# Five float32 projections of a vision tower as three products of rounded halves each

## The chip, the cores and the metric

The kernel runs on one core of one Trainium2 chip. The metric is the device time of one execution in microseconds; the time before is a median of three.

## What is computed

Sixteen images of 3 x 256 x 256 go through an edge filter, two attentions and a mixture of experts. Cut to what matters:

```python
gray = einsum('bchw,c->bhw', x, w)                      # then two 3x3 Scharr filters
h = abs(edges).sum(1) / 2                               # 256 x 256 per image
h = concat([cls_tok, h], 1)                             # 257 rows of 256
# attention 1: 16 heads of 16, window of 128, causal
qkv = layernorm(h) @ W_qkv                              # 256 -> 768     (q1, k1, v1)
h = h + attention(qkv) @ W_out                          # 256 -> 256     (out1)
# attention 2: 16 query heads, 4 key heads, rotary positions
y = layernorm(h)
qkv = rmsnorm(y, ln1) @ wqkv.T                          # 256 -> 384     (qkv2)
y = y + attention(rope(qkv)) @ wo.T                     # 256 -> 256     (out2)
# experts: softmax over 8 logits, the best 2, a gated MLP each, width 512
h = h + y + moe(rmsnorm(y, ln2))
```

All inputs and the output are float32. The class token sees only itself, so its row is the same for all images and is worked out once.

## The kernel before

All engines are programmed by hand: five instruction streams and semaphores between them, each stream strictly in the order in which it is written. Phase A works on the images, 256 rows of 256 as two tiles of 128 (`NT = 2`), the width as two halves of 128 (`KT = 2`). Phase M then runs 72 tiles of 128 expert rows, two in rotation.

The order of phase A is the same list for every engine. Each entry is a stage of one image, and `go_through` has each engine emit its own share of it. `run(before, now, then, others)` lays out one attention of one image: eight score pairs `s0..s7` (TensorE: masks and q k products; VectorE: their maxima, in `maxima`), eight turned score pairs `st0..st7` (ScalarE: exponentials), four `mt` (maxima turned into rows, which SyncE moves into the query stack `qst`) and four `pv` (products with the values). Between them it puts the stages of other images from tables: `FRONT` (norm1, tr_y1, q1, k1, v1), `MIDDLE` (o1, n1, tr_o1, out1, sum2, norm2, hn, tr_y2, qkv2, rope, qk2), `BACK` (second attention's end, router), `EDGES` (convolution and sum1), `IMAGE` (grey). A number in a table is a place: 2p stands ahead of `st` of pair p, 2p + 1 behind it. `FIRST` and `LAST` are the uneven ends, and `CLASS` holds the class token's stages.

A projection needs its rows turned. `tr` turns four 128 x 128 blocks into one PSUM bank, ScalarE copies the bank to the slot's `yT` (`take`, L825), and TensorE multiplies. `project_T` (L1036: q1, k1) has the weights as the stationary operand and `yT` as the moving one; `project` (L1046: v1, out1, out2) and `project_qkv2` (L1136) have `yT` stationary and the weights moving. All are float32. Two PSUM banks, 6 and 7, go round all these uses (`gbank`), and a bank is free again when its reader has added to `bank6_read` or `bank7_read`.

Other products work on rounded float32 (`F32R`) in parts already: a high part by a rounding copy on ScalarE, a low part by a difference on VectorE, then products of the parts. So the convolution (L1014), the scores (the query and key stacks hold the parts) and the experts (L1243). For q1 and k1 the results are split so as they leave PSUM (`high`, `lowpart`).

At the start all constants are loaded and every engine waits for all of them. VectorE then makes the filter bands and puts the columns of `w_qkv1` for queries and keys in another order (L1313, L1314). `class_scale` multiplies `w_qkv2` by the norm's weights.

## Time and profile before

| | |
|---|---|
| median of 3 runs | 1538.56 us (1534.1 to 1541.37) |
| profiled execution | 1530.15 us, span 1528.2 us, granted TensorE clock 0.955 |
| TensorE (PE) | 1319.9 us busy, 86% |
| VectorE (DVE) | 887.1 us, 58% |
| ScalarE (ACT) | 556.5 us, 36% |
| GpSimd (POOL) | 388.2 us, 25% |
| DMA | 151.92 MB, 99 GB/s |

The rows below show a start and a length in microseconds, the engine, the line of the kernel, the operation, the tile written and the tiles read, and the shape. Matmuls overlap in the pipeline, so the distance between two starts tells what one costs, and the recorded length does not. A bracket at the end of a row is the time for which the engine stood idle ahead of it and what ended that.

### The profile page before, as it was taken

To read this page: it belongs to the slowest core of one execution; us is meant where nothing else is said; L and a number is where in the kernel's file an instruction comes from. 1 tells how busy PE (TensorE), PEld (TensorE's weight loads), DVE (VectorE), ACT (ScalarE), POOL (GpSimd) and SP (SyncE) were. 2 spreads that over 40 slices of the span, in tenths; PEclk is the share of its full clock that TensorE was granted. 3 is DMA by queue.
4 is the path that set the end of the run, shared out by engine and by line. 5 is a ranking of instruction groups with operands and counts; after the bars stand their busy time and mean duration, and the time that the engine had idled before them with its cause. 6 is when DMAs were issued, how large, how long until landed. Compare 5 with 4: busy or idle time off the path is not lost.

```text
span 1528.2 us, 28948 instructions
## 1 busy us (share of the span) xinstructions
PE 1319.9 (86%) x9511; PEld 1064.5 (70%) x9512; DVE 887.1 (58%) x3141; ACT 556.5 (36%) x1001; POOL 388.2 (25%) x541
## 2 busy tenths in 40 slices
PE   0577799999999999999999998867279999999994
PEld 0465677778777777777778777655168888888883
DVE  4346577777777776776777776735823333333331
ACT  1133244444444444444444444434422222222221
POOL 6002022123123122122122122122423333333332
PEclk9799899999999999999999999977589999999997
DMA  3331524524534534444344344226333332222324
GB/s 125 84 99 43 153 68 127 157 73 121 156 86 122 143 99 122 119 118 126 104 129 130 90 112 120 62 68 215 127 100 52 50 51 49 49 49 49 49 49 131
DMA packets 74007, 151.92 MB, mean 99 GB/s; under 512 B 12315, under 2 KB 51916, under 8 KB 70252
## 3 DMA queue, kind: packets, MB, share of 16 engines
q1 hardware_dynamic: 60222, 131.77, 30.0%
q0 software_dynamic: 13680, 18.77, 7.1%
q8 instruction: 64, 1.05, 0.3%
q14 instruction: 41, 0.34, 0.1%
HBM read 96.99 MB, written 55.33 MB: 100 GB/s over the span
## 4 chain that ended last, share of the span: by engine, by line
PE 65%; DVE 9%; DMA 9%; SPq 5%; ACT 5%; issue 4%; POOL 2%; POOLq 0%; DVEq 0%; ACTq 0%
PE unit L1243 6%; PE bank L1243 6%; PE unit L1123 5%; DMA qst<-shift 4%; PE bank L1099 4%; PE bank L1046 4%; PE bank L1014 4%; PE bank L1036 4%; ACT prob L843 4%; PE unit L1258 4%; PE bank L1258 3%; PE unit L1124 3%; PE bank L1136 3%; DMA qd<-qhl 3%; SPq L551 3%
## 5 line engine op out<-in xcount | busy, mean ns | idle before, releaser
L843 ACT ACTIVATE prob<-unit 128x768 f32<-128x768 f32 x256 | 207.8, 812 | 203.0 <-PE unit L1126 196.1
L1124 PE MATMUL unit<-qst,kst 128*128 128x256 f32 x512 | 201.4, 422 | 0.0
L1123 PE MATMUL unit<-mask_t,identb 128*128 128x384 bf16 x512 | 172.9, 338 | 26.4 <-DMA qst<-shift 21.8
L1483 DVE TENSOR_REDUCE mx<-unit 128x2 f32<-128x512 f32 (+1 forms) x256 | 175.5, 685 | 3.5 <-PE unit L1072 2.5
L1072 PE MATMUL unit<-kst,qst 128*128 128x256 f32 (+1 forms) x512 | 159.6, 370 | 0.0
L1071 PE MATMUL unit<-mask_s,identb 128*128 128x256 bf16 (+1 forms) x512 | 138.7, 289 | 4.2 <-DVE mx L1483 3.7
L1478 DVE COPY scls<-bank 128x2 f32<-128x2 f32 x256 | 39.9, 156 | 149.9 <-PE bank L1065 148.1
L446 POOL TENSOR_TENSOR idle<-small 128x1 f32<-128x1 f32 x159 | 30.0, 189 | 376.7 <-DMA acc<-yo,orow 169.1
L1099 PE MATMUL bank<-prob,v 128*17 128x256 f32 (+1 forms) x2048 | 110.7, 335 | 13.0 <-ACT prob L843 6.3
L776 POOL DMA_INDIRECT acc<-yo,orow x72 | 112.6, 1564 | 12.1 <-issue 2.8
L1126 PE MATMUL unit<-qst,kst 128*128 128x128 f32 x512 | 115.1, 225 | 0.0
L1065 PE MATMUL bank<-kst,qst 128*128 128x130 f32 x512 | 110.0, 297 | 0.0
L1124 PEld LDWEIGHTS unit<-qst,kst 128*128 128x128 f32 x512 | 102.6, 200 | 7.1 <-issue 3.4
L1479 DVE TENSOR_REDUCE mx<-bank 128x2 f32<-128x260 f32 x256 | 107.1, 418 | 0.0
L1072 PEld LDWEIGHTS unit<-kst,qst 128*128 128x128 f32 x512 | 105.7, 206 | 0.0
L1243 PE MATMUL unit<-w13h,xT 128*128 x288 | 100.0, 408 | 1.0 <-DVE xT L1734 1.0
L1243 PE MATMUL bank<-w13h,xT 128*128 x288 | 99.2, 405 | 0.5 <-issue 0.2
L1126 PEld LDWEIGHTS unit<-qst,kst 128*128 128x128 f32 x512 | 99.2, 194 | 0.0
L1739 DVE TENSOR_TENSOR sg<-sg,unit 128x512 f32<-128x512 f32 x36 | 24.8, 688 | 119.7 <-ACT sg L927 119.7
L1739 DVE TENSOR_TENSOR sg<-sg,bank 128x512 f32<-128x512 f32 x36 | 24.8, 688 | 119.6 <-ACT sg L927 119.6
L825 ACT ACTIVATE shift<-bank 8x256 f32<-8x256 f32 x128 | 47.0, 367 | 124.6 <-PE bank L1082 124.6
L1099 PEld LDWEIGHTS bank<-prob,v 128*17 128x17 f32 x2048 | 47.5, 97 | 60.9 <-ACT prob L843 25.8
(271 smaller groups left out, 2984.8 us busy)
## 6 DMA issues: line engine op xcount, KB each, us to landing
qst<-qd SPq DMA_DIRECT2D x124, 256.0 KB
qd<-qhl SPq DMA_DIRECT2D x32, 512.0 KB, 2.9
kst<-kd SPq DMA_DIRECT2D x60, 258.0 KB, 5.5
xin<-in_x SPq DMA_DIRECT2D x32, 384.0 KB, 6.6
xt<-hs SPq DMA_DIRECT2D x72, 132.0 KB, 2.1
kd<-khl SPq DMA_DIRECT2D x16, 516.0 KB, 3.9
w13l<-in_w SPq DMA_DIRECT2D x8, 1024.0 KB, 8.4
kst<-kd SPq DMA_DIRECT2D x64, 64.5 KB, 2.9
```

Of the source, the lines that this page charges most:

```text
L776: pool.indirect_dma_start(out=acc, in_=yo[n][:], in_offset=None, compute_op=ALU.add, out_offset=bass.IndirectOffsetOnAxis(ap=orow[n][:, 0: ...
L843: act.activation(prob[p % 4][:], unit[1][:, :, 0:TC], ACT.Exp).then_inc(sem("exp"), 1)
L1065: ins = pe.matmul(near[:, u * QC:(u + 1) * QC], qst[held][:, n, 0:P], kst[held][:, key_place(n, a), 0:QC], start=False, stop=(u == 1))
L1071: pe.matmul(bank[u][:, skip:KC], identb[:], mask_s[:, a, QC + skip:SC], start=True, stop=False)
L1072: ins = pe.matmul(bank[u][:, skip:KC], qst[held][:, n, P:2 * P], kst[held][:, key_place(n, a), skip:KC], start=False, stop=True)
L1099: ins = pe.matmul(bank[5][32 * j:32 * j + HD + 1, c + t * P:c + 2 * P], z.v[a][:, t, h // rep], w[:, t * 2 * P:2 * P + t * P], start=(t == ...
L1123: pe.matmul(o[:, 0:TC], identb[:], mask_t[:, a], start=True, stop=False)
L1124: pe.matmul(o[:, 0:2 * P], kst[held][:, key_place(n, a), 2:P + 2], qst[held][:, n], start=False, stop=False)
L1126: ins = pe.matmul(o[:, 2 * P:TC], kst[held][:, key_place(n, a), P + 2:KC], qst[held][:, n, P:2 * P], start=False, stop=True)
L1243: ins = pe.matmul(bank[2 + 2 * n + half][:], xT[n][:, part, k * P:(k + 1) * P], w[:, bass.ds(e, 1), k, half * FFN:(half + 1) * FFN], start ...
L1479: dve.tensor_reduce(z.mx[:, 0, heads], near, AX.X, ALU.max).then_inc(sem("max"), 1)
L1483: dve.tensor_reduce(z.mx[:, 1, heads], far[:, :, skip:KC], AX.X, ALU.max).then_inc(sem("max"), 1)
```

## The change

The weights of five projections (q, k and v of the first attention, its output, and the second attention's q, k, v) are kept as a rounded high part and a rounded rest. The turned rows of these projections are split the same way as they leave PSUM: ScalarE writes `yT_high` (stage `tr_y1`, `tr_o1`, `tr_y2`, function `rows_high`), VectorE writes `yT_low` (new stages `ly1`, `lo1`, `ly2`, function `rows_low`) and it is VectorE that then frees the bank. Each float32 product becomes three: high by high, low weights by high rows, high weights by low rows (`levels`). The second output projection (`project_whole`) and the router stay float32. One `yT_high`, one `yT_low` and one `yT` serve both slots. The raw weights land in buffers that are used later for something else, two of them in two transfers each, and are split by the new stages `w_low`, `cls_scale` and `cls_low`; the new order of the columns comes with that. The class token's rows are not split, so its float32 products with these weights are made once with each part. The class token's residual is saved from `Z.res` in its own stage and no longer at the end of phase A. A gap in the memory plan keeps the experts' weights where they don't collide.

```diff
-        w_qkv1 = sb(A, "w_qkv1", [P, KT, 3 * D])
-        w_out1 = sb(A, "w_out1", [P, KT, D])
-        w_qkv2 = sb(A, "w_qkv2", [P, KT, 384])
+        w_qkv1 = [sb(A, f"w_qkv1{c}", [P, KT, 3 * D], F32R) for c in "hl"]
+        w_out1 = [sb(A, f"w_out1{c}", [P, KT, D], F32R) for c in "hl"]
+        w_qkv2 = [sb(A, f"w_qkv2{c}", [P, KT, 384], F32R) for c in "hl"]
+        yT_high = sb(A, "yT_high", [P, KT, 2 * P], F32R)
+        yT_low = sb(A, "yT_low", [P, KT, 2 * P], F32R)
...
+        yT = sb(A, "yT", [P, KT, 2 * P])
         late(slots[1])
+        for z in slots:
+            z.yT = yT
...
+        raw_qkv1 = [prob[2 + k][:].rearrange("p u c -> p (u c)") for k in range(KT)]
+        raw_out1 = slots[1].tmp
+        raw_qkv2 = [t[:].rearrange("p t d -> p (t d)")[:, 0:384] for t in (slots[1].y, slots[1].res)]
...
-        FRONT = {4: ["norm1", "tr_y1"], 6: ["q1", "lq1", "k1"], 9: ["lk1"], 15: ["v1"]}
-        MIDDLE = {2: ["o1", "n1"], 4: ["tr_o1"], 5: ["out1", "sum2"], 6: ["norm2"], 7: ["hn"], 8: ["tr_y2"],
-                  10: ["qkv2"], 13: ["rope"], 15: ["qk2", "low2"]}
+        FRONT = {4: ["norm1", "tr_y1"], 5: ["ly1"], 6: ["q1", "lq1", "k1"], 9: ["lk1"], 15: ["v1"]}
+        MIDDLE = {2: ["o1", "n1"], 4: ["tr_o1"], 5: ["lo1", "out1", "sum2"], 6: ["norm2"], 7: ["hn"], 8: ["tr_y2"],
+                  9: ["ly2"], 10: ["qkv2"], 13: ["rope"], 15: ["qk2", "low2"]}
...
-        LAST_MIDDLE = {0: ["o1"], 1: ["n1", "tr_o1"], 2: ["out1"], 3: ["sum2"], 4: ["norm2"], 5: ["hn"], 6: ["tr_y2"], 7: ["qkv2"],
+        LAST_MIDDLE = {0: ["o1"], 1: ["n1", "tr_o1"], 2: ["lo1", "out1"], 3: ["sum2"], 4: ["norm2"], 5: ["hn"], 6: ["tr_y2"], 7: ["ly2", "qkv2"],
...
+                       14: ["ly1"],
...
-        FIRST = ([(1, 0, x) for x in ("gray", "gray_h", "gray_l", "cls_norm", "conv0", "cls_turn", "conv1", "cls_qkv", "sum1", "norm1",
-                                      "cls_keys", "tr_y1", "q1", "lq1", "k1", "lk1", "queries0", "keys0", "v1", "cls_scale")]
+        FIRST = ([(1, 0, x) for x in ("gray", "gray_h", "gray_l", "cls_norm", "conv0", "cls_turn", "w_low", "conv1", "cls_qkv", "sum1", "norm1",
+                                      "cls_keys", "tr_y1", "ly1", "q1", "lq1", "k1", "lk1", "queries0", "keys0", "v1", "cls_scale", "cls_low")]
...
-                             (small[:], c_small), (ident[:], c_ident), (w_qkv1[:], wqkv1),
+                             (small[:], c_small), (ident[:], c_ident), *((raw_qkv1[k], wqkv1[:, k]) for k in range(KT)),
...
-            for dst, src in ((rope[:], c_rope), (w_out1[:], wout1), (w_qkv2[:], wqkv2), (w_out2[:], wo2),
+            for dst, src in ((rope[:], c_rope), (raw_out1[:], wout1), *((raw_qkv2[k], wqkv2[:, k]) for k in range(KT)), (w_out2[:], wo2),
...
+            def class_saved(i, s):
+                after(sp, "res2")
+                sp.dma_start(acc[CLS_ROW:CLS_ROW + 1], Z.res[0:1, 0]).then_inc(sem("cls_saved"), 16)
...
+            def first_weights_rounded(i, s):
+                for k in range(KT):
+                    act.activation(w_qkv1[0][:, k, 0:4 * P].rearrange("p (m d h) -> p m d h", m=4, d=HD),
+                                   raw_qkv1[k][:, 0:4 * P].rearrange("p (m h d) -> p m d h", m=4, d=HD), ACT.Copy)
+                    ins = act.activation(w_qkv1[0][:, k, 4 * P:], raw_qkv1[k][:, 4 * P:], ACT.Copy)
+                ins.then_inc(sem("w_high"), 1)
+
+            def other_weights_rounded(i, s):
+                for k in range(KT):
+                    act.activation(w_qkv2[0][:, k], raw_qkv2[k], ACT.Copy, scale=lnw[:, 0, k:k + 1])
+                act.activation(w_out1[0][:], raw_out1[:], ACT.Copy).then_inc(sem("w_high"), 1)
...
+            def rows_high(i, s, g):
+
+                act.wait_ge(*written(i, s, g))
+                act.activation(yT_high[:], full(i, s, g), ACT.Copy).then_inc(sem(f"{g}_high"), 1)
...
-            for g in ("tr_y1", "tr_o1", "tr_y2", "tr_o2", "tr_x"):
-                share[g] = lambda i, s, g=g: take(i, s, g, slots[s].yT[:], full(i, s, g))
+            for g in ("tr_y1", "tr_o1", "tr_y2"):
+                share[g] = lambda i, s, g=g: rows_high(i, s, g)
+            for g in ("tr_o2", "tr_x"):
+                share[g] = lambda i, s, g=g: take(i, s, g, yT[:], full(i, s, g))
...
-                for k in range(KT):
-                    ins = pe.matmul(gbank(i, s, g)[:, 0:width], fk[k], w[:, k], start=(k == 0), stop=(k == KT - 1))
+                for n, w in enumerate(parts):
+                    for k in range(KT):
+                        ins = pe.matmul(gbank(i, s, g)[:, 0:width], fk[k], w[:, k].bitcast(F32) if len(parts) > 1 else w[:, k],
+                                        start=(n + k == 0), stop=(n == len(parts) - 1 and k == KT - 1))
...
+            def levels(w, s):
+
+                return (w[0], yT_high), (w[1], yT_high), (w[0], yT_low)
...
             def project_T(i, s, g, w, c0):
 
                 g_free(pe, i, s, g)
                 for m in range(2):
                     for k in range(KT):
-                        ins = pe.matmul(gbank(i, s, g)[:, m * 2 * P:(m + 1) * 2 * P],
-                                        w[:, k, c0 + m * P:c0 + (m + 1) * P], slots[s].yT[:, k],
-                                        start=(k == 0), stop=(k == KT - 1))
+                        for n, (part, rows) in enumerate(levels(w, s)):
+                            ins = pe.matmul(gbank(i, s, g)[:, m * 2 * P:(m + 1) * 2 * P],
+                                            part[:, k, c0 + m * P:c0 + (m + 1) * P], rows[:, k],
+                                            start=(k == 0 and n == 0), stop=(k == KT - 1 and n == 2))
                 ins.then_inc(sem("g_written"), 1)
 
             def project(i, s, g, w, c0):
@@ -1043,8 +1080,18 @@
                 g_free(pe, i, s, g)
                 for t in range(NT):
                     for k in range(KT):
-                        ins = pe.matmul(gbank(i, s, g)[:, t * D:(t + 1) * D], slots[s].yT[:, k, t * P:(t + 1) * P],
-                                        w[:, k, c0:c0 + D], start=(k == 0), stop=(k == KT - 1))
+                        for n, (part, rows) in enumerate(levels(w, s)):
+                            ins = pe.matmul(gbank(i, s, g)[:, t * D:(t + 1) * D], rows[:, k, t * P:(t + 1) * P],
+                                            part[:, k, c0:c0 + D], start=(k == 0 and n == 0), stop=(k == KT - 1 and n == 2))
+                ins.then_inc(sem("g_written"), 1)
+
+            def project_whole(i, s, g, w):
+
+                g_free(pe, i, s, g)
+                for t in range(NT):
+                    for k in range(KT):
+                        ins = pe.matmul(gbank(i, s, g)[:, t * D:(t + 1) * D], yT[:, k, t * P:(t + 1) * P],
+                                        w[:, k], start=(k == 0), stop=(k == KT - 1))
                 ins.then_inc(sem("g_written"), 1)
 
...
-                        ins = pe.matmul(gbank(i, s, g)[:, 0:384], slots[s].yT[:, k, t * P:(t + 1) * P], w_qkv2[:, k],
-                                        start=(k == 0), stop=(k == KT - 1))
+                        for n, (part, rows) in enumerate(levels(w_qkv2, s)):
+                            ins = pe.matmul(gbank(i, s, g)[:, 0:384], rows[:, k, t * P:(t + 1) * P], part[:, k],
+                                            start=(k == 0 and n == 0), stop=(k == KT - 1 and n == 2))
...
-            queries_keys = ra[:].rearrange("p n c -> p (n c)")[:, 0:4 * P]
-            for k in range(KT):
-                link(dve.tensor_copy(queries_keys, w_qkv1[:, k, 0:4 * P]))
-                link(dve.tensor_copy(w_qkv1[:, k, 0:4 * P].rearrange("p (m d h) -> p m d h", m=4, d=HD),
-                                     queries_keys.rearrange("p (m h d) -> p m d h", m=4, d=HD)))
...
+            def first_weights_low(i, s):
+                dve.wait_ge(sem("w_high"), 1)
+                for k in range(KT):
+                    link(dve.tensor_tensor(w_qkv1[1][:, k, 0:4 * P].rearrange("p (m d h) -> p m d h", m=4, d=HD),
+                                           raw_qkv1[k][:, 0:4 * P].rearrange("p (m h d) -> p m d h", m=4, d=HD),
+                                           w_qkv1[0][:, k, 0:4 * P].bitcast(F32).rearrange("p (m d h) -> p m d h", m=4, d=HD),
+                                           ALU.subtract))
+                    link(dve.tensor_tensor(w_qkv1[1][:, k, 4 * P:], raw_qkv1[k][:, 4 * P:], w_qkv1[0][:, k, 4 * P:].bitcast(F32),
+                                           ALU.subtract))
+                dve.memset(idle[:, 2:3], 0.0).then_inc(sem("w_qkv1"), 1)
...
+            def other_weights_low(i, s):
+                dve.wait_ge(sem("w_high"), 2)
+                for k in range(KT):
+                    link(dve.scalar_tensor_tensor(out=w_qkv2[1][:, k], in0=raw_qkv2[k], scalar=lnw[:, 0, k:k + 1],
+                                                  in1=w_qkv2[0][:, k].bitcast(F32), op0=ALU.mult, op1=ALU.subtract))
+                link(dve.tensor_tensor(w_out1[1][:], raw_out1[:], w_out1[0][:].bitcast(F32), ALU.subtract))
...
+            def rows_low(i, s, g):
+                dve.wait_ge(sem(f"{g}_high"), i * 2 + s + 1)
+                dve.tensor_tensor(yT_low[:], full(i, s, g), yT_high[:].bitcast(F32), ALU.subtract).then_inc(read_sem(i, s, g), 1)
```

The order of VectorE's instructions around the first output projection (`mx` are the row maxima of a score pair, `h` is the sum that takes the projection, `bn` and `st` are its statistics), before:

```order
L1479 TENSOR_REDUCE mx<-bank 128x2
L1482 COPY scls<-unit 128x2
L1483 TENSOR_REDUCE mx<-unit 128x2
L1548 TENSOR_TENSOR h<-hf,bank 128x512
L1455 BN_STATS bn<-h 128x6 x2
```

and in the changed kernel:

```order
L1540 TENSOR_REDUCE mx<-bank 128x2
L1543 COPY scls<-unit 128x2
L1544 TENSOR_REDUCE mx<-unit 128x2
L1600 TENSOR_TENSOR yT_low<-bank,yT_high 128x512
L1613 TENSOR_TENSOR h<-hf,bank 128x512
L1516 BN_STATS bn<-h 128x6 x2
```

The difference stands between the maxima of the score pair and the sum.

VectorE around the turn of the rows for the second attention (`hf`, `bnf`, `stf`, `vaf` are the sum and statistics of the next image's edges), before:

```order
L1483 TENSOR_REDUCE mx<-unit 128x2
L1525 TENSOR_TENSOR hf<-hf,tmpf 128x512
L1455 BN_STATS bnf<-hf 128x6 x2
L1458 MEMSET idle 128x1
L1460 BN_AGGR stf<-bnf 128x2 x2
L1527 TENSOR_SCALAR vaf<-stf 128x2
L1478 COPY scls<-bank 128x2
```

and now:

```order
L1544 TENSOR_REDUCE mx<-unit 128x2
L1600 TENSOR_TENSOR yT_low<-bank,yT_high 128x512
L1586 TENSOR_TENSOR hf<-hf,tmpf 128x512
L1516 BN_STATS bnf<-hf 128x6 x2
L1519 MEMSET idle 128x1
L1521 BN_AGGR stf<-bnf 128x2 x2
L1588 TENSOR_SCALAR vaf<-stf 128x2
L1539 COPY scls<-bank 128x2
```

Here the difference has come ahead of the whole sum of the next image.

TensorE at the first output projection (`qst`, `kst` are the stacks of the scores), before:

```order
L1123 MATMUL unit<-mask_t,identb 128x384
L1124 MATMUL unit<-qst,kst 128x256
L1126 MATMUL unit<-qst,kst 128x128
L1046 MATMUL bank<-w_out,yT 128x256 x4
L1061 MATMUL bank<-mask_s,identb 128x260
```

and now:

```order
L1173 MATMUL unit<-qst,kst 128x128
L1084 MATMUL bank<-w_out1h,yT_high 128x256
L1084 MATMUL bank<-w_out1l,yT_high 128x256
L1084 MATMUL bank<-w_out1h,yT_low 128x256
L1084 MATMUL bank<-w_out1h,yT_high 128x256
L1084 MATMUL bank<-w_out1l,yT_high 128x256
L1084 MATMUL bank<-w_out1h,yT_low 128x256
```

The group of three comes four times, so twelve products stand where four stood; nothing else has moved on TensorE.

## Rows read from the trace of the kernel before

**Rows 1.** Busy us of each engine, 125 to 930 us; clock, DMA share, GB/s.

```profile
125.00:930.00 805.00, 750.71 (x6340) 0.99 0.41 113
```

**Rows 2.** What TensorE waited for there: us, times, longest.

```profile
PE unit L1123 <- DMA qst<-shift: 20.0, 15, 4.8
PE bank L1046 <- ACT yT L825: 8.9, 13, 0.7
```

**Rows 3.** Windows of q1 with k1, v1, out1, qkv2; busy PE, PEld, DVE, ACT, POOL.

```profile
628.08:631.53 3.45, 3.45 (x19) 2.94 (x18) 2.62 (x9) 0.81 (x2) 0.33 (x1) 1.00 0.25 81
642.82:644.59 1.77, 1.77 (x10) 1.47 (x10) 1.56 (x13) 0.81 (x1) 0.00 (x0) 1.00 0.13 30
653.08:654.91 1.83, 1.83 (x9) 1.53 (x9) 0.00 (x0) 0.81 (x1) 0.00 (x0) 1.00 1.07 310
664.93:667.51 2.58, 2.58 (x10) 1.43 (x9) 1.23 (x4) 0.71 (x2) 0.95 (x2) 1.00 0.01 3
```

**Rows 4.** Timeline of TensorE: convolution, one turned score stage, the router's products.

```profile
600.10 0.40 PE L1014 MATMUL bank<-gray_h,band_h 128*128 128x512 f32 x1
...
602.21 0.39 PE L1018 MATMUL bank<-halo,edgew 70*128 70x512 f32 x1
...
611.58 0.33 PE L1123 MATMUL unit<-mask_t,identb 128*128 128x384 bf16 x1
...
612.28 0.28 PE L1061 MATMUL bank<-mask_s,identb 128*128 128x260 bf16 x1
...
636.78 0.95 PE L1177 MATMUL bank<-w_gate,yT 128*128 128x8 f32 x8
637.59 0.32 PE L1123 MATMUL unit<-mask_t,identb 128*128 128x384 bf16 x1
```

**Rows 5.** Timeline: a low part behind its high part, then ahead of out1.

```profile
615.59 0.69 DVE L1466 SCALAR_TENSOR_TENSOR qhl<-bank,qhl 128x512 fp32r<-128x512 f32 x1 [0.85 <-ACT qhl L830]
...
652.01 0.69 DVE L1483 TENSOR_REDUCE mx<-unit 128x2 f32<-128x516 f32 x1
...
652.43 0.60 ACT L825 ACTIVATE yT<-bank 128x512 f32<-128x512 f32 x1 [0.29 <-PE bank L1028]
```

**Rows 6.** Timeline ahead of q1.

```profile
625.53 0.60 ACT L825 ACTIVATE yT<-bank 128x512 f32<-128x512 f32 x1 [2.52 <-PE bank L1028]
...
627.16 0.69 DVE L1609 TENSOR_TENSOR res<-y,h 128x512 f32<-128x512 f32 x1
...
627.78 0.16 DVE L1478 COPY scls<-bank 128x2 f32<-128x2 f32 x1
```

**Rows 7.** Timeline around qkv2.

```profile
662.72 0.68 DVE L1525 TENSOR_TENSOR hf<-hf,tmpf 128x512 f32<-128x512 f32 x1
...
663.79 0.57 ACT L825 ACTIVATE yT<-bank 128x512 f32<-128x512 f32 x1
...
664.64 0.16 DVE L1478 COPY scls<-bank 128x2 f32<-128x2 f32 x1
...
668.52 0.28 PE L1071 MATMUL unit<-mask_s,identb 128*128 128x256 bf16 x1
```

**Rows 8.** Timeline of the first 70 us.

```profile
29.34 0.42 DVE L1313 COPY ra<-w_qkv 128x512 f32<-128x512 f32 x1
...
31.50 0.15 DVE L1320 COPY rr<-small 128x1 f32<-128x1 f32 x1
...
49.52 5.41 PE L1036 MATMUL bank<-yT,w_qkv 128*128 128x256 f32 x16 [0.69 <-ACT yT L825]
...
69.56 0.38 PE L1061 MATMUL bank<-mask_s,identb 128*128 128x260 bf16 x1 [12.91 <-DMA kst<-kd]
```

**Rows 9.** Timeline of TensorE: the class token's products.

```profile
43.63 1.03 PE L956 MATMUL unit<-w_qkv,yT 128*128 128x256 f32 x4
44.50 1.05 PE L956 MATMUL unit<-yT,w_qkv 128*128 128x128 f32 x8
...
95.99 1.53 PE L990 MATMUL bank<-w_qkv,yT 128*128 128x384 f32 x4 [0.25 <-ACT yT L825]
```

51 lines of the change are left out of this document (28 added, 23 removed).

## The prediction, made before the changed kernel had run

> **What bounds the kernel now.** I read first the table of windows, to see which engine fills each stage: between 125 and 930 us TensorE is busy 750.71 of 805 us at a granted clock of 0.99 [rows 1]. No other engine can be the limit there; only the order of work around TensorE's gaps can. The reader should then look at TensorE's waits in that stretch [rows 2]: 20.0 us for the transfer of the row maxima, 8.9 us for ScalarE's copy of turned rows. The change touches neither: the 0.7 us waits on the copy stand ahead of the second output projection, which stays float32. So the four sets of products that change start today almost without a wait: TensorE runs on into them, and every 0.1 us that their start slips is 0.1 us of the span.
>
> Is a slip swallowed by the maxima's wait? I followed one half turn of the timeline. That transfer is queued behind the query transfers, which start from the second attention's turned queries. From those transposes to the end of the wait no changed product runs, so a gain or loss elsewhere only moves both. I count it whole.
>
> **What the products cost now.** The windows table over one image gives their stretches [rows 3]: q1 and k1 together 3.45 us, v1 1.77, out1 1.83, qkv2 2.58. The eight float32 products of the 3.45 us run as 16 instructions, 0.216 each; 512 columns at 2.4 GHz would be 0.213, so each instruction pays its 256 columns twice. Sum 9.63 us per image, 154 us over 16.
>
> **What they will cost.** Each product becomes three rounded ones: 48 of 256 columns per image (q1, k1, v1, out1) and 12 of 384 (qkv2). No row shows a run of rounded products of 256 columns, so I bound it.
> - Nine rounded products of 512 columns in the convolution take 602.21 - 600.10 = 2.11 us, 0.234 each [rows 4]: 0.021 lies on top of the 0.213 of its columns.
> - A stage of six (two each of 384, 256 and 128 columns, 1536 in all) takes 612.28 - 611.58 = 0.70 us [rows 4], where the columns are 0.64: 0.010 on top of each, or 0.137 for each rounded one of 256 columns if all of it belongs to those two.
> - Can its weights be loaded in time? Eight float32 products of 8 columns, all weight load, take 637.59 - 636.78 = 0.81 us [rows 4], 0.101 per load. That is just less than the 0.107 of 256 columns, so the load hides.
>
> I take 0.107 + 0.017, between the two, = 0.124 us for 256 columns (ends 0.110 and 0.138) and 0.177 for 384. Then q1 and k1 take 24 x 0.124 = 2.98, v1 1.49, out1 1.49, qkv2 12 x 0.177 = 2.12: 8.08 against 9.63, or 1.55 us saved per image, 25 us in all. That is the whole gain; the ends of the price move it by 0.7 either way.
>
> The Trainium skill ("TensorE: Matmul & The Clock Gate", Part 3, What overlaps and what doesn't) says that a weight load overlaps a product in flight only when its row group differs. By it each rounded product would pay its load, 0.107 + 0.101 = 0.208 us; the third rival is this.
>
> **What the change adds: a wait ahead of three of the four.** The turned rows now leave PSUM twice: ScalarE's rounded copy, then VectorE's difference, which reads PSUM too. Both the difference's length, 0.69 us, and its start right behind a ScalarE copy are seen in the same pattern of qhl [rows 5]. Place by place:
> - *out1.* ScalarE's copy runs 652.43 to 653.03, and out1 starts at 653.08 [rows 5]. VectorE is free (its last maximum ends at 652.70). The difference ends about 653.76; out1 starts at 653.83, 0.75 later. Behind it on VectorE stands the sum that waits for out1 anyway. A first weight load that could not be made ahead adds 0.1. End: 653.83 + 0.1 + 1.49 = 655.42 against 654.91: **+0.51**.
> - *q1.* The copy ends at 626.13, but VectorE is in the row sums of the other image until the residual sum that starts at 627.16; what follows it started at 627.78 [rows 6]. There the difference goes: 627.78 to 628.47. q1 can start at 628.52 instead of 628.08. End of k1: 628.52 + 0.1 + 2.98 = 631.60 against 631.53: **+0.07**. The maxima of the score pair behind it come 0.6 later; their next user on TensorE comes after k1, so it costs nothing.
> - *qkv2.* The copy ends at 664.36. The difference is put ahead of the next image's sum1 chain on VectorE, so it is also a block at the head: the chain, which ran from 662.72 to 664.64 [rows 7], waits until 665.02 and ends at 666.95. qkv2 starts at 665.14, not 664.93; end 665.14 + 0.1 + 2.12 = 667.36 against 667.51: **-0.15**. The second score pair's near and far maxima stand behind the chain (0.4 and 0.7 us) and end about 668.2; TensorE needs it for the far product that stood at 668.52 [rows 7] and now comes at about 668.35. It just fits.
> - *v1* waits for nothing new: 1.49 + 0.04 - 1.77 = **-0.24**.
>
> Sum per image +0.51 + 0.07 - 0.15 - 0.24 = +0.19 us, times 16: **+3 us**. The 25 us saved go into the waits and into first loads: 0.75 + 0.44 + 0.21 + 0.3 = 1.7 us per image. VectorE gets 48 differences of 0.69, 33 us, but where TensorE doesn't wait for them they lie in its idle time.
>
> **Before the first scores.** Two copies and two moves of weights leave VectorE ahead of the first image, 31.50 - 29.34 = 2.16 us of chain [rows 8]. Behind the convolution's first half come four ScalarE roundings, two of 512 columns and two of 256 (some 1.8 us, at 0.60 for 512 as in the copy [rows 5]), and four differences (some 2.2 us at 0.69 for 512), which hold back sum1 by about 1.7. The class token's first products stay float32 but double: their 4 and 8 instructions take 0.9 and 0.9 us now [rows 9], so 1.7 more, partly beside sum1 and ahead of tr_y1. The difference ahead of q1 adds 0.75. Two more transfers of constants are issued ahead of the wait on all of them, 0 to 0.9. q1 starts today at 49.52, and q1 and k1 take 5.2 us there, partly at the low clock [rows 8]; the rounded ones save 0.7. I make it +0.5 at the point where TensorE waits until 69.56 for keys [rows 8]. In the class token's later stages four instructions double to eight at two places, 1.36 us at the wider one [rows 9] and 0.86 at the other (four of 0.216): +2. Together **+2.5**, from 0 to 5. The weights' other splits lie in the 12.9 us that TensorE waits for keys; without that cover they would cost about 3. The class row's own transfer moves from the end to the class stage, where its sum is done when the queue gets to it: nothing. The experts (from 1120 us on) are untouched.
>
> **Sum.** +3 + 2.5 = +5.5 us. Against the profiled execution's 1530.15 us that is 1535.7. The three runs shown have a median of 1538.56, 0.55% above the profiled one, so I forecast 1538.56 + 5.5 = **1544 us**.
>
> **Rivals.**
> - *The products are cheaper, and it is faster.* With 0.110 us per rounded product the sum per image is 0.19 - 0.67 - 0.12 = -0.6, -9.6 over 16, and with +1 ahead of the scores -9: 1530. For it: the six-product stage has only 0.010 on top. Against: the only run of purely rounded products has 0.021. It decides from about 0.112 downwards (each 0.001 is 0.06 us per image, 1 us in all). Chance 0.16.
> - *VectorE's queue becomes a wait.* The blocked sum1 chain makes the far maximum late, TensorE stalls ahead of the far product, and the split ahead of q1 is late where the other image's sums run longer. The fit at 668.35 has 0.1 us; every tenth that the copy or the chain slips beyond that is a tenth of span per image. With 0.5 us per image, +8 on top of my sum: 1552. For it: VectorE gets 33 us more, and its order is fixed. Against: the three places worked out above leave it room, if little. Chance 0.2.
> - *Loads do not hide under rounded products* (the rule above). 60 x (0.208 - 0.124), with the 384s alike, is 5 us per image, 81 in all: 1625. Against it: float32 products of 256 columns have a load each as well and come every 0.216, of which 0.213 are columns [rows 3]; the convolution's every 0.234 [rows 4]. Chance 0.02.
> - *The first part stretches*: the class products at the low clock and late DMA, +8 in place of +2.5: 1550. Chance 0.07.
>
> My own case has 0.55.
>
> **How the numbers follow.** The price of a rounded product alone takes the 16 images from -9.6 to +15.7 (0.98 each at 0.138), and the first part is 0 to 5: 1529 to 1559 at the utmost. I give 1530 to 1557, which takes in the cheap products at one end and the crowded VectorE at the other. 0.5% is 7.7 us, about what a measurement here can tell from nothing. Faster by more than that needs the cheap products: 0.15. Slower by more: part of the second rival, the third, the fourth, and the upper part of my own case (which stands at +5.5): 0.30. Within: 0.55.
>
> **What would show it.** In the profile after: rounded projections every 0.12 to 0.13 us; out1's wait on VectorE's low part, about 0.75 each, 10 to 12 us in all; q1's, 0.3 to 0.5; qkv2's 0.2. TensorE's busy time falls by some 20 us and its idle time grows as much. The maxima's wait stays near 20 us. It is wrong if the products' spacing lies outside 0.115 to 0.135, if the waits ahead of q1 are absent, or if the maxima's wait shrinks by what the others grow.

## The result

The changed kernel takes 1542.8 us in the median of 20 runs (1538.13 to 1546.91), the kernel before, beside it, 1539.56 us (20 runs, 1530.79 to 1548.49). The ratio is **1.0036**, 95% interval 1.0019 to 1.0054: 5.5 us slower by it (the medians alone are 3.2 apart), inside the 0.5% that I called a measurement's grain, though the interval lies wholly above 1. Five more rounds gave 1.0031 (1.0012 to 1.0051). The profiled execution has a span of 1544.8 us, that of before 1528.2.

First the same table of windows as [rows 1], over the steady stage (busy us of TensorE, of its weight loads, of VectorE, ScalarE and GpSimd, then clock, DMA share, GB/s), the kernel before and the changed one.

```profile
125.00:930.00 805.00, 750.71 (x6340) 610.01 (x6338) 581.97 (x2077) 354.58 (x632) 168.06 (x239) 0.99 0.41 113
125.00:930.00 805.00, 734.66 (x6563) 614.69 (x6562) 611.09 (x2118) 349.86 (x624) 169.54 (x240) 0.99 0.41 114
```

TensorE's busy time there is down by 16 us, VectorE's is up by 29. Next, what TensorE waited for in the whole execution (us in total, times, longest). The first line answers to the first of [rows 2]: 20.8 of its 24.8 us lie between 125 and 930 us, where the kernel before had 20.0. The others are new.

```profile
PE unit L1170 <- DMA qst<-shift: 24.8, 18, 4.7
...
PE bank L1084 <- DVE yT_low L1600: 11.4, 16, 2.3
...
PE bank L1073 <- DVE yT_low L1600: 4.1, 8, 1.5
PE unit L984 <- DVE idle L1409: 4.1, 1, 4.1
...
PE bank L1184 <- DVE yT_low L1600: 1.4, 2, 0.7
```

L1084 is out1 (and v1, which doesn't wait), L1073 q1, L1184 qkv2, L1600 the rows' difference. L984 is the class token's first products, which wait for the difference of the first weights. The same waits seen from the weight loads, which are a row each in the trace and start ahead of the products:

```profile
PEld bank L1084 <- DVE yT_low L1600: 13.9, 16, 2.5
...
PEld bank L1073 <- DVE yT_low L1600: 6.5, 11, 1.7
...
PEld bank L1184 <- DVE yT_low L1600: 5.0, 15, 0.9
```

These sum to 25.4 us, the products' rows to 16.9. A product's row shows idle time only beyond the recorded end of the product ahead, and that end is modelled. Which of the two sums is nearer to what the waits cost, the experiments will tell. Now the place that [rows 5] showed, ahead of out1 and through it.

```profile
603.76 0.60 ACT L876 ACTIVATE yT_high<-bank 128x512 fp32r<-128x512 f32 x1
...
604.39 0.69 DVE L1600 TENSOR_TENSOR yT_low<-bank,yT_high 128x512 fp32r<-128x512 f32 x1 [0.39 <-ACT yT_high L876]
...
605.14 0.39 PE L1084 MATMUL bank<-w_out1h,yT_high 128*128 128x256 f32 x1 [0.16 <-DVE yT_low L1600]
605.36 0.28 PE L1084 MATMUL bank<-w_out1l,yT_high 128*128 128x256 f32 x1
605.48 0.28 PE L1084 MATMUL bank<-w_out1h,yT_low 128*128 128x256 f32 x1
...
606.67 0.28 PE L1108 MATMUL bank<-mask_s,identb 128*128 128x260 bf16 x1
```

Read the starts, not the lengths. The first product takes 0.22 us, 0.10 more than the rest: its load starts with it (605.14 in the rows of the loads) and not ahead of it. The other eleven come every 0.119 us (606.67 - 605.36 = 1.31). All twelve take 1.53 us, the float32 products took 1.83 [rows 3]. The other three groups read the same way: q1 and k1 2.96 us (638.80 to 641.76) for 3.45, v1 1.48 for 1.77, qkv2 2.20 (616.91 to 619.11) for 2.58, its products of 384 columns every 0.174.

The Trainium skill ("TensorE: Matmul & The Clock Gate", Part 3, What overlaps and what doesn't) has a weight load overlap a product in flight only when the row group differs. The trace disagrees here: 0.119 us between products with a load each leaves no room for a load of 0.101 [rows 4] beside 0.107 of columns. The 0.10 that the first product takes longer, with its load exposed, shows the same size for these loads.

So the product groups are nearly as forecast (8.17 us per image for 8.08). To find where the time is instead, I took a landmark, an instruction that comes once per image: the first product of the rank stage (L1188 before, L1239 after). What runs up to the first landmark is the first part, what comes from the second to the twelfth the body, and from there to the sixteenth the last stretch.

```profile
290.08 0.18 PE L1188 MATMUL bank<-pick,prefix 128*128 128x8 bf16 x1
...
875.76 0.18 PE L1188 MATMUL bank<-pick,prefix 128*128 128x8 bf16 x1
```

```profile
300.64 0.18 PE L1239 MATMUL bank<-pick,prefix 128*128 128x8 bf16 x1
...
885.06 0.18 PE L1239 MATMUL bank<-pick,prefix 128*128 128x8 bf16 x1
```

The first fence is the kernel before, the second the changed one. Between the two marks lie ten images: 585.68 us before, 584.42 after. The median step from image to image is 58.50 and 58.43. **In the steady body the change gains about 0.1 us per image; the loss is ahead of it**, where the first rank stands at 231.27 us before and at 242.18 after. The last stretch took 220.8 us before and 227.2 after.

Two places make up most of the first part's loss. Ahead of the first scores the difference of the first weights is made behind the rounding, and TensorE stands idle for it; the class token's products, both halves, then run at about half their speed (the first four instructions 1.87 us, 45.76 to 47.63, where the same four took 0.87 in [rows 9]; the granted clock was 0.50 from 45 to 49 us).

```profile
42.60 1.02 DVE L1403 TENSOR_TENSOR w_qkv1l<-prob,w_qkv1h 128x512 fp32r<-128x512 f32 x1 [7.53 <-ACT w_qkv1h L818]
...
45.76 2.08 PE L984 MATMUL unit<-w_qkv1h,yT 128*128 128x256 f32 x4 [4.10 <-DVE idle L1409]
...
53.83 0.39 PE L1073 MATMUL bank<-yT_high,w_qkv1h 128*128 128x256 f32 x1 [1.48 <-DVE yT_low L1600]
...
71.74 0.38 PE L1108 MATMUL bank<-mask_s,identb 128*128 128x260 bf16 x1 [13.06 <-DMA kst<-kd]
```

The rows answer to [rows 8]: q1 started at 49.52 and starts at 53.83, 4.3 us later, and the scores at 69.56 and at 71.74, only 2.2 later. The 2.1 between are q1 and k1: from the start of q1 to that of v1 they took 5.24 us before, partly at a clock of 0.50, and 3.19 after, at 1.00. The second place is the first image's out1.

```profile
133.72 0.42 DVE L1500 TENSOR_SCALAR gray_raw<-xin 128x512 f32<-128x512 f32 x1
...
136.92 0.68 DVE L1600 TENSOR_TENSOR yT_low<-bank,yT_high 128x512 fp32r<-128x512 f32 x1
...
137.66 0.58 PE L1084 MATMUL bank<-w_out1h,yT_high 128*128 128x256 f32 x1 [2.31 <-DVE yT_low L1600]
138.03 0.42 PE L1084 MATMUL bank<-w_out1l,yT_high 128*128 128x256 f32 x1
...
140.39 0.54 PE L1170 MATMUL unit<-mask_t,identb 128*128 128x384 bf16 x1
```

The difference stands on VectorE behind the gray sums of another image and a score pair's maxima, so TensorE waits 2.31 us, and the twelve products then take 2.73 us instead of 1.53. Windows of the same stretch, and of an earlier one, with the granted clock third from the end:

```profile
90.00:94.00 4.00, 2.04 (x9) 1.56 (x8) 0.50 (x2) 0.60 (x1) 0.00 (x0) 0.50 0.45 128
94.00:98.00 4.00, 4.00 (x25) 2.39 (x24) 1.36 (x3) 0.38 (x1) 0.00 (x0) 0.50 0.81 268
134.00:138.00 4.00, 1.69 (x12) 1.45 (x13) 3.47 (x9) 0.60 (x1) 0.00 (x0) 0.75 0.01 2
138.00:142.00 4.00, 4.00 (x20) 3.91 (x20) 1.34 (x3) 0.04 (x1) 0.00 (x0) 0.50 0.00 0
```

0.50 is 1.2 GHz, the lower of the two levels; the kernel before has 1.00 in all four windows. Most of the second image's second convolution (95.87 to 99.22) fell into the first of these stretches.

The low level makes up much of what the first part lost. The same windows from 40 to 240 us, before, after, and in the run further down that leaves the rows' difference out:

```profile
40.00:240.00 200.00, 154.44 (x1108) 122.28 (x1108) 111.06 (x376) 63.88 (x118) 24.75 (x36) 0.91 0.34 96
40.00:240.00 200.00, 149.00 (x1077) 121.28 (x1076) 112.19 (x351) 61.94 (x114) 21.16 (x31) 0.85 0.31 84
40.00:240.00 200.00, 154.69 (x1193) 127.50 (x1191) 115.23 (x382) 67.79 (x125) 24.98 (x36) 0.91 0.34 96
```

The second profile of each kernel has 0.91 and 0.86. An estimate from this: 0.05 to 0.06 of the clock over 200 us is 10 to 12 us of TensorE's work at full speed, at most, since part of it falls into waits.

### The profile page after: what moved, and what is told of

Same layout as the page of the kernel before. It is cut to its first block, busy times and chain, and to the rows that moved or that the text cites. A ratio compares the mean times of both kernels' runs of the same rounds, so it can differ in the third digit from the quotient of the medians.

```text
span 1544.8 us, 29690 instructions
## 1 busy us (share of the span) xinstructions
PE 1317.9 (85%) x9851; PEld 1084.1 (70%) x9852; DVE 921.7 (60%) x3191; ACT 559.9 (36%) x1008; POOL 389.5 (25%) x541
## 4 chain that ended last, share of the span: by engine, by line
PE 66%; DVE 12%; ACT 7%; DMA 4%; issue 4%; SPq 3%; POOL 2%; POOLq 0%; DVEq 0%; ACTq 0%
PE unit L1294 6%; PE bank L1294 6%; PE bank L1146 5%; PE unit L1170 5%; ACT prob L863 4%; PE bank L1046 4%; PE unit L1309 3%; PE bank L1309 3%; PE bank L1073 3%; PE bank L1084 3%; PE unit L1171 3%; PE bank L1184 2%; PE unit L1118 2%; PE unit L1119 2%; PE bank L1129 2%
## 5 line engine op out<-in xcount | busy, mean ns | idle before, releaser
L1170 PE MATMUL unit<-mask_t,identb 128*128 128x384 bf16 x512 | 174.6, 341 | 29.3 <-DMA qst<-shift 24.8
```

What stands on the lines that cost most here:

```text
L1170: pe.matmul(o[:, 0:TC], identb[:], mask_t[:, a], start=True, stop=False)
```

## Experiments

The theory after the result: the rounded products save about 1.6 us per image; the waits for the rows' low part give nearly all of it back in the body, and more than that in the first part. The rivals: the products save little, or VectorE's extra work is late in other places too, or the loss is a matter of the clock in one execution. The landmark serves for every run; "per image" is the median step over the 11 steps from the second rank on, so that a step with a stretch at the half clock doesn't enter.

### The changed kernel and the kernel before, each once more

> The changed kernel once more, unaltered, for a second profile and a second ratio beside the other runs. Theory (products cheaper by about 25 us in all, given back by the waits for the rows' low part, by the first part and by the tail): again 1.002 to 1.005 of before, waits of out1, q1 and qkv2 for VectorE's low part again 16 to 17 us in all. What this profile decides: whether the 6 us that the first profile pair shows after 930 us are there again (then they belong to the change) or not (then they were in the run).

> The kernel before, unaltered, for a second profile. Both theories: ratio 1.00. What it decides: the first pair of profiles stands 16.6 us apart where the medians stand 5 apart. If the spread is in the run (stretches at the half clock that come in one execution and not in another), this profile ends some us later than 1528.2 us, with such a stretch in it; the first rank stays at 231 us and an image of the body at 58.4 to 58.6 us, which the change would then lower by about 0.1 only.

The changed kernel: ratio 1.0031 (1.0012 to 1.0051), first rank at 242.68 us, 58.46 per image, mark to last rank 222.1, the low parts' waits (by the products' rows) 19.8 us instead of 16.9. The expectation said 16 to 17; q1's were seen 12 times and not 8. So the first part's loss and the body are properties of the change, and so is the low clock of the first part, 0.85 and 0.86 in the two profiles: it is no accident of one execution. The last stretch took 5 us less than in the first profile of the changed kernel, so these were in the run; 1.3 to 2.4 us are left against the two profiles of before (220.8 and 219.7). Over all runs that keep the rows' difference it takes 221.8 to 227.6 us (most of them have one long step near 930 us), and 219.2 in the one run that leaves it out. So a loss there belongs to the change, of a size that changes from run to run.

The kernel before: 0.9987 (0.9967 to 1.0006), first rank 232.93 us, and a profiled span of 1543.9 us, 15.7 more than the first one. Its body holds steps of 61.05, 64.02 and 62.39 us among others of 58.3 to 59.3. The longest has this in it (a wait, then windows with the clock third from the end):

```profile
694.57 0.50 PE L1123 MATMUL unit<-mask_t,identb 128*128 128x384 bf16 x1 [3.49 <-DMA qst<-shift]
```

```profile
692.00:696.00 4.00, 1.43 (x8) 1.43 (x8) 1.32 (x7) 0.24 (x1) 1.08 (x1) 0.73 0.47 120
696.00:700.00 4.00, 4.00 (x15) 3.37 (x15) 2.09 (x8) 0.81 (x1) 0.00 (x0) 0.50 0.06 20
700.00:704.00 4.00, 4.00 (x26) 3.55 (x24) 1.29 (x2) 1.88 (x3) 0.00 (x0) 0.92 0.02 4
```

TensorE waited 3.5 us for the maxima once, where the waits in the body of the first profile stay below 1.6 us, and it ran at the lower level afterwards. Such a step costs 2.5 to 5.5 us more than the 58.50 of the first profile and comes in one execution and not in another. Two profiles of each kernel average 1536.1 and 1542.3 us, 6.2 apart, which fits the ratio; a single pair would have said 16.6, or 0.9. The median step of before is 58.50 in the first profile; in the second it is 58.91, with the disturbed ones in it. The changed kernel's ten images took 584.42 and 584.66 us in its two profiles, so against the undisturbed 585.68 the gain in the body, "about 0.1", has held.

### Products in float32 inside the new waits

```diff
-                return (w[0], yT_high), (w[1], yT_high), (w[0], yT_low)
+                return ((w[0], yT_high),)
...
```

In the lines left out both operands are read as float32.

> Everything of the changed kernel stays (roundings, differences, waits, order), only each group of three rounded products becomes one float32 product of the rounded high parts; both low parts are missing from the sums. The projections of one image take 8.15 us in the changed kernel's profile (q1 and k1 2.96, v1 1.46, out1 1.53, qkv2 2.20), 9.63 in that of before. Theory: 1.48 us more per image, 24 us in all, about 1566 us, 1.019 of before. Rival, rounded products with their loads save next to nothing here and the waits are small too: at most 8 us more.

Measured: 1568.76 us, 1.0194 (1.0168 to 1.022), 26.8 more than the changed kernel where 24 were expected. Per image 60.05 us against 58.43.

```profile
369.27 0.18 PE L1239 MATMUL bank<-pick,prefix 128*128 128x8 bf16 x1
...
909.78 0.18 PE L1239 MATMUL bank<-pick,prefix 128*128 128x8 bf16 x1
```

Nine images in 540.51 us. In these waits the rounded products are worth 1.62 us per image, 26 us in all. That they save little is refuted.

### No low part of the rows

```diff
-                act.activation(yT_high[:], full(i, s, g), ACT.Copy).then_inc(sem(f"{g}_high"), 1)
+                act.activation(yT_high[:], full(i, s, g), ACT.Copy).then_inc(read_sem(i, s, g), 1)
...
-                return (w[0], yT_high), (w[1], yT_high), (w[0], yT_low)
+                return (w[1], yT_high), (w[0], yT_high), (w[1], yT_high)
...
-                     "ly1": lambda i, s: rows_low(i, s, "tr_y1"), "lo1": lambda i, s: rows_low(i, s, "tr_o1"),
-                     "ly2": lambda i, s: rows_low(i, s, "tr_y2"),
```

> VectorE's difference of the turned rows is left out (48 instructions of 0.69 us), the third product reads the high part of the rows once more in its place, so the number and shape of TensorE's products stay and the low part of the rows is missing from the sums. Theory: the 16.9 us of waits for the low part go, and with them up to 3 us ahead of the first scores: 17 to 20 us less than the changed kernel, about 1524 us, 0.991 of before. Rival, VectorE crowded elsewhere: 33 us less work on VectorE gives more than 20 us. Rival, the waits only turn into others (the transfer of the maxima stands behind them): less than 8 us, and the maxima's wait grows by the rest.

Measured: 1511.58 us, 0.9826 (0.9801 to 0.9852), 30 us less than the changed kernel. That is more than my 17 to 20, and by the letter of the expectation the crowded VectorE. The landmark splits the 30 us, here against the second profile of the changed kernel: 11.6 up to the first rank, 15.4 over the eleven steps behind it, 2.9 in the last stretch. The moves below decide on the crowded VectorE.

```profile
288.14 0.18 PE L1239 MATMUL bank<-pick,prefix 128*128 128x8 bf16 x1
...
858.79 0.18 PE L1239 MATMUL bank<-pick,prefix 128*128 128x8 bf16 x1
```

Per image 57.04 us, 1.39 less than with the difference and 1.46 less than before the change. The 1.46 is what the rows of the four groups give as well, 9.63 [rows 3] less 8.17. And the 1.39 is close to the 20.0 us that the weight loads' rows have for these waits between 125 and 930 us (11.1, 4.8 and 4.1), 1.43 for each of 14 images; I had taken the 16.9 us of the products' rows, which have 12.3 there. No other wait shrinks in the table of waits by more than 1.5 us. The first rank stands at 231.06 us, as before the change, 11.1 us earlier than with it. That does not make the doubled class products and the weights' splits free: the scores start at 72.03 us here, 2.5 later than before and no earlier than with the differences. From there to the first rank it takes 159.0 us, 161.7 before and 170.4 with the change. So the differences of the rows, and the low clock that comes with their waits, cost 11.4 us behind the first scores, and the splits' 2.5 us are hidden by what the rounded products save. At 90 to 98 us the clock is at 1.00 in this run.

```profile
90.00:94.00 4.00, 2.57 (x29) 1.54 (x28) 1.45 (x4) 0.60 (x1) 0.00 (x0) 1.00 0.49 155
94.00:98.00 4.00, 4.00 (x26) 3.26 (x25) 1.20 (x4) 1.79 (x4) 0.00 (x0) 1.00 0.73 242
```

### out1 behind the score pair; the residual sum behind q1's difference

```diff
-        MIDDLE = {..., 5: ["lo1", "out1", "sum2"], 6: ["norm2"], ...
+        MIDDLE = {..., 5: ["lo1"], 6: ["out1", "sum2", "norm2"], ...
```

> One move in the steady order: out1 goes from ahead of the score pair 7 to behind it, the difference ahead of it stays where it is, so the pair's 1.6 us on TensorE cover it. Theory: out1's wait (8.9 us in 14 images of the steady body, and its exposed first load, 0.1 each) goes and nothing else comes, since the rows of the second norm are ready 2.0 us ahead of their transposes: 8 to 11 us less than the changed kernel, about 1533 us. Rival, the second norm becomes late or the maxima's wait takes it over: less than 4 us, with a wait ahead of the transposes of the second norm or a maxima wait above 24 us.

Measured: 1534.44 us, 0.9991 (0.9972 to 1.0009), 7.5 us less than the changed kernel, just under the 8 to 11 expected; 57.70 us per image, 0.73 less. TensorE now runs into out1:

```profile
598.16 0.36 PE L1119 MATMUL unit<-kst,qst 128*128 128x258 f32 x1
598.36 0.28 PE L1084 MATMUL bank<-w_out1h,yT_high 128*128 128x256 f32 x1
598.48 0.28 PE L1084 MATMUL bank<-w_out1l,yT_high 128*128 128x256 f32 x1
```

Its first product takes 0.12 us like the rest, where it took 0.22, and the wait is gone in the steady order (two are left, in the uneven first and last turns, 4.2 us). Nothing of its size came in its place: the second norm's wait ahead of its transposes is 4.6 us in all against 3.7, the maxima's 22.2 against 24.8. The second edit:

```diff
-        BACK = {..., 5: ["sum3"], 6: ["xn"], ...
+        BACK = {..., 5: ["sum3"], 6: ["res", "xn"], ...
```

`res` is the residual sum `z.y + z.h0`, taken out of `sum3`; it stands ahead of `xn` in the last turns too.

> The move of out1 behind the score pair as in the run before, and the residual sum (0.69 us on VectorE) goes behind the difference that q1 waits for. Theory: q1's waits (2.7 us in 7 images of the steady body, 6.5 us at the weight loads in all) go as well: 2 to 4 us less than with out1 moved alone, 57.7 us or less per image in the body in place of 57.9. Rival: the residual sum then holds the last norm or the row's transfer and nothing is won.

Measured: 1528.34 us, 0.995 (0.9928 to 0.9971), 6.1 us less than with out1 moved alone, more than expected. Per image 57.25; five images in a row took 285.55 us (294.41 to 579.96), 57.11 each. This is all but the 57.04 of the kernel without any difference, so what is left of the rows' split costs 0.1 to 0.2 us per image, and most of that is qkv2's (4.1 us of 6.0 between 125 and 930 us by the loads' rows, out1's one long wait of the first part left out). VectorE still makes all 48 differences: it was their place, not its load.

### The first part

```diff
-        FIRST_MIDDLE = {..., 1: ["n1", "tr_o1"], 2: ["lo1", "out1"], ...
+        FIRST_MIDDLE = {..., 1: ["n1", "tr_o1", "lo1"], 2: ["out1"], ...
```

> One instruction of VectorE is moved, once: the rows' difference ahead of the first out1 stands ahead of the next image's gray sums instead of behind them and a score pair's maxima. In the changed kernel's profile TensorE waits 2.31 us there (till 137.66 us), and its clock then is at half until 142.7, so the twelve products take 2.73 us where they take 1.53 elsewhere. Theory (a long wait in the first part costs itself and a stretch at the low clock): 4 to 7 us less than the changed kernel, the clock at 1.00 between 134 and 142 us. Rival (the wait alone counts, or the gray sums are late in its place): 0 to 2.5 us.

Measured: 1541.19 us, 1.0033 (1.0009 to 1.0058), against 1.0031 to 1.0036: **nothing** that these intervals show. The first rank came 4.4 us earlier (238.07), but the time did not follow.

```profile
133.19 0.63 PE L1060 MATMUL bank<-ident,tmp 128*128 128x128 f32 x4 [1.54 <-DVE tmp L1577]
...
135.23 0.39 PE L1084 MATMUL bank<-w_out1h,yT_high 128*128 128x256 f32 x1 [0.64 <-DVE yT_low L1600]
```

```profile
134.00:138.00 4.00, 3.36 (x19) 3.03 (x18) 3.41 (x7) 0.46 (x1) 0.00 (x0) 0.69 0.01 2
138.00:142.00 4.00, 3.89 (x40) 3.21 (x39) 3.85 (x16) 1.73 (x4) 0.72 (x1) 0.88 0.00 0
```

The wait shrank from 2.31 to 0.64, and yet the clock was low in part of the stretch (from about 135.5 to 139 us): the theory that the clock stays at 1.00 there once the long wait is gone is wrong. In this profile two later steps have 61.55 and 61.70 us, at a granted clock of 0.91 over 860 to 880 and 920 to 940 us.

```diff
-        FIRST = ([... "cls_norm", "conv0", "cls_turn", "w_low", "conv1", ...
+        FIRST = ([... "cls_norm", "w_low", "conv0", "cls_turn", "conv1", ...
```

> One stage is moved: the rounding and the difference of the first weights stand ahead of the first convolution's copy on ScalarE and VectorE, where both engines are idle (ScalarE until 39.15 us, VectorE until 42.60 us), instead of behind it. Theory: the wait of 4.10 us ahead of the class token's products goes, the first row sums start at about 43.0 in place of 45.7, q1 at about 48.5 in place of 53.8 us, first scores 66 to 67 in place of 71.7: 5 us less at the scores. How much reaches the end depends on the clock behind it: 3 to 7 us less than the changed kernel. Rival (the first part's loss is in the doubled class products, not in where the weights are split): at most 1.5 us less.

Measured: 1538.77 us, 1.0005 (0.9985 to 1.0025), 3.2 us less than the changed kernel by the medians, at the low end of the 3 to 7 expected. The weights' differences now run where VectorE was idle, and the class products follow the convolution at full speed.

```profile
35.03 1.04 DVE L1403 TENSOR_TENSOR w_qkv1l<-prob,w_qkv1h 128x512 fp32r<-128x512 f32 x1
```

```profile
43.28 1.03 PE L984 MATMUL unit<-w_qkv1h,yT 128*128 128x256 f32 x4
44.14 1.03 PE L984 MATMUL unit<-w_qkv1l,yT 128*128 128x256 f32 x4
...
67.94 0.38 PE L1108 MATMUL bank<-mask_s,identb 128*128 128x260 bf16 x1 [13.12 <-DMA kst<-kd]
```

The scores start 3.8 us earlier, not 5, and the first rank 5.5 us earlier (236.64).

> Only the two moves of the first part together: first weights split early, and the difference ahead of the first out1 one step earlier. Theory (the first part costs the change some 11 us at the first rank, of which the wait for the weights and the one long wait ahead of out1 are the larger half): first rank at 232 to 234 us in place of 242, an image of the body unchanged at 58.4 us, 5 to 9 us less than the changed kernel, 0.998 of before. Rival (each of the two gave 3 and 1 us in the median, what is won early is lost in the body or the tail): 4 us or less.

Measured on another chip, beside the second profile of the kernel before: 1540.11 us, 0.999 (0.9969 to 1.0011), against 1.0031 to 1.0036 for the changed kernel: some 6.5 us less. The first rank is at 236.50 us and not at 232 to 234, hardly earlier than with the weights moved alone. The scores start at 69.42 us here and at 67.94 there, q1 and k1 having run partly at a clock of 0.55 to 0.60; behind the scores the second move gives 1.6 us more (167.1 for 168.7). Some 4 us of the first part's 10 stay.

### All moves, and the class token's products once

The diff is the four above, and the last `lo1` one step earlier as the first.

> All moves together: out1 behind the pair, the residual sum behind q1's difference, the first weights split early, and the differences ahead of the first and the last out1 one step earlier. No product, copy or difference is added or left out. Theory (what the change lost, it lost by where the differences stand): the sum of the parts, 18 to 24 us less than the changed kernel, about 1521 us, 0.989 of before. Rival (the parts overlap, the clock takes it back): 10 us or less below the changed kernel.

Measured: 1521.6 us, **0.9908** (0.9877 to 0.994), 20 us less than the changed kernel, as expected: the first rank at 230.68 us, 57.31 per image. The first rank is now ahead of before's, since the steady moves reach into the first part too (the first turn uses the same `MIDDLE`). No work was taken out.

```diff
-                    [(fc[:, 0:D], [(fk[k], w[:, k, 2 * D:3 * D].bitcast(F32)) for w in w_qkv1 for k in range(KT)])]
+                    [(fc[:, 0:D], [(fk[k], raw_qkv1[k][:, 2 * D:3 * D]) for k in range(KT)])]
-                     "cls_out": ... class_product(i, s, "cls_out", "cls_o", w_out1, D),
+                     "cls_out": ... class_product(i, s, "cls_out", "cls_o", [raw_out1], D),
```

> All moves as before, and the class token's value product and its first output product read the unsplit float32 weights once in place of the high and low parts one after the other (its key and second-attention products stay doubled, since their columns are turned or scaled). Eight float32 instructions of 256 columns fall away, 0.22 each at full clock: theory 1.5 to 2 us less than all moves alone, about 1519.5 us. Rival (the class stage lies beside other work): no difference.

Measured on the other chip: 1525.53 us, 0.9889 (0.9863 to 0.9916). The intervals of the two overlap, so the 1.5 to 2 us are neither shown nor refuted. This is the fastest ratio of a kernel that computes all of it.

## Why the prediction was right, and where it was not

The forecast was 1544 us in 1530 to 1557; 1542.8 came, and "within 0.5%" was the likeliest. The sum was +5.5 us, and the two ratios give +5.5 and +4.8. That the number fits so closely is partly luck: two terms of it were wrong, in opposite directions. For the body, per image (the measured entries are differences of one series of steps, 58.50, 57.04, 57.25, 57.70, 58.43, so that they add up is no further proof):

| term | forecast, us | measured, us | from |
|---|---|---|---|
| rounded product, 256 and 384 columns | 0.124, 0.177 | 0.119, 0.174 | rows after |
| products saved | -1.55 | -1.46 | 58.50 less 57.04, no differences; 1.62 inside the waits |
| out1's wait and first load | 0.85 | 0.73 | out1 moved |
| q1's wait and first load | 0.54 | 0.45 | residual sum moved |
| qkv2's wait and first load | 0.31 | 0.21 | 57.25 less 57.04 |
| v1's first load | 0.04 | in the above | |
| sum | +0.19 | -0.07 | step of the landmark |

- **What bounds it, and that a gain or loss counts whole.** Held: 1.46 us less in the rows of the products, with no new wait, is 1.46 us less per image, though the maxima's wait lies in every half turn. That wait stayed near 20 us, as said: 20.8 between 125 and 930 us, and 21.7 without the differences.
- **The price of a product.** Held, 4% below my value and inside both ends. The third rival, loads that don't hide, would have given 1625 us and is refuted for these products.
- **The waits of out1, q1 and qkv2.** Held in place, cause and order; each about 0.1 us smaller than forecast. The "10 to 12" us for out1 came out at 11.4 by the products' rows; by these rows q1 would be too small (2.7 us in 7 waits for 14 images of the steady stage). The loads' rows and the moved stages agree with the forecast.
- **The body, +3 us.** Missed, by the sum of small errors, 0.26 us per image: measured about -0.1, so -1 us over the 16 instead of +3.
- **VectorE crowded.** Refuted: with all its 48 differences left in and two stages moved, an image takes within 0.2 us of one without any.
- **Before the first scores +0.5, class stages +2.** This step failed. q1 came 4.3 us later and not 1.2 (my +0.5 with the 0.7 that q1 and k1 were to save), since I priced the weights' rounding and difference at 1.8 and 2.2 us by contiguous copies and they took 2.7 and 3.0, and since I let the doubled class products lie beside the row sums while they waited for the weights and ran at half speed. At the scores only 2.2 us of it were left, by luck: q1 and k1 ran at the full clock and gave back 2.1 us instead of 0.7. And I stopped there: I counted the first three images at the body's +0.19. Their out1 and q1 stand behind other entries of VectorE's list, and the clock from 40 to 240 us fell from 0.91 to 0.85, for which my sum had no term. The first rank is 10.3 us late (mean of two profiles each), where 3 were forecast. The rival "the first part stretches", +8, to which I gave 0.07, has the size of what happened in this stretch, and of its mechanism the class products at the low clock; the late DMA was not seen, and the waits for the rows' difference were not in it.
- **TensorE's busy time falls by some 20 us.** Missed: 1319.9 to 1317.9 us, 1309.9 in the second profile. Recorded lengths of 0.28 us that start every 0.12 overlap, and every stretch at the half clock adds to it.

Why +10 in the first part, -1 in the body and +1 to +7 in the last stretch end at +5 and not at +10 or more isn't settled. The second profile of before lost some 13 us to late maxima and stretches at the half clock within the body, the two of the changed kernel had none of that until 930 us; the changed kernel's times also scatter over 9 us and those of before over 18. The fastest of 20 runs each stand 7.3 us apart (1530.79 and 1538.13), the fastest beside the second profile 7.0 (1530.85 and 1537.84), the medians 3.2 and 5.0. That the changed kernel has fewer such stretches would close the sum and fits these times, but two profiles of each don't show it. For the same reason the first part's single move that gave 4.4 us at the first rank and nothing in the median stays open.

## What to carry to other kernels

An operand that is split as it leaves PSUM has its reader wait for the second engine's pass; put that pass at once, and one block of independent products between it and the reader, and a wait that ate nearly the entire gain (1.4 of 1.5 us per image here) is gone, but for 0.2 us, without any work taken out. A place that works in the steady order must be looked up again in the first and the last turn, where other stages stand ahead of it in the queue. Compare kernels by a landmark per turn as well as by the span: it told a gain of 0.1 us per image from a loss of 10 us at the start, which two spans 16 us apart hid.

## What was not expected of the hardware

- A rounding copy on ScalarE of 512 columns took 1.10 and 1.06 us where it read the raw weights in steps of 16 float32 and wrote them in a row; a plain one from PSUM took 0.60. VectorE's difference with one of its two sources read in such steps took 1.02 us, a plain one 0.69.
- One late transfer (3.49 us of waiting till 694.57) went with a granted clock of 0.50 from 696 to 700 us and of 0.73 and 0.92 in the 4 us on either side. The same program had three image steps 2.5 to 5.5 us too long, each with a late transfer and such a stretch, in one profile and none in the other: spans of 1543.9 and 1528.2 us. A wait just as long (3.49 us till 928.25, in the run with the first part's two moves) was followed by a clock of 1.00.
- The Trainium skill ("TensorE: Matmul & The Clock Gate", Part 2, Back-to-back issue gap) has 262 cycles between isolated products of 256 columns and 518 for 512, 0.109 and 0.216 us at 2.4 GHz. The spacing here, with a weight load for each, was somewhat above both: 0.119 us at 256 columns and 0.234 at 512 [rows 4].
